# Second attention: five of a projection group's eight products in one step, the rest one a step

### What does this kernel compute?

```python
def proj(W, bb):
    return (x @ W.T + bb).reshape(b, s, NH, HD).transpose(0, 2, 1, 3)
Q, K, V = (proj(Wq, bq), proj(Wk, bk), proj(Wv, bv))
scores = jnp.einsum('bnqd,bnkd->bnqk', Q, K) / np.sqrt(HD)
attn = jax.nn.softmax(scores, axis=-1)
attended = jnp.einsum('bnqk,bnkd->bnqd', attn, V)
```

### What does the change do?

In the second attention the products of two groups are laid out over a block of 16 steps. Of the first group five products stand in the third step (index 2) and three in the next three steps, one each; the second group has one in each of the last eight. Before, a group took eight steps with 0, 0, 1, 1, 2, 1, 1 and 2 products. VectorE's operations on the weights go from 9 a half block to 11 in the first 20 half blocks and 8 after them, and its copy of a block's first group moves ahead of the last two of its half block. GpSimd's units are shared out anew between the loads of the projections' weights. The first attention keeps its order (the table is only written out over 16 steps).

```diff
-PROJECT_AT = [(), (), (0,), (1,), (2, 3), (4,), (5,), (6, 7)]
+PROJECT_AT = [[(0, c) for c in cs] for cs in ((), (), (0,), (1,), (2, 3), (4,), (5,), (6, 7))] * 2
+PROJECT_AT = PROJECT_AT[:8] + [[(1, c) for _, c in cs] for cs in PROJECT_AT[8:]]
+PROJECT_BY_RECIP = [[], [], [(0, c) for c in range(5)], [(0, 5)], [(0, 6)], [(0, 7)], [], []] + [[(1, c)] for c in range(8)]
+LOAD_AT = [0, 0, 3, 15, 28, 38, 47, 57]
...
             if layer == 1:
-                for u in range(11 * (hp - 2) - 8 if hp > 2 else 0, 11 * (hp - 2) + 3):
+                for u in range(*LOAD_AT[hp - 1:hp + 1]):
                     prep.gpsimd_unit(g, u)
...
-            for u in range(58, len(prep.units)):
+            for u in range(LOAD_AT[-1], len(prep.units)):
...
                 if h % 2 == 0 and h >= 2:
                     weigh(h // 2 - 1)
-                advance(units, 7)
-                if h < 56:
+                rest = 9 if h < 20 else 6
+                if h % 2 == 0 and h < 56:
+                    advance(units, rest - 2)
                     qk_copy(8 + h)
+                    advance(units, 2)
+                else:
+                    advance(units, rest)
+                    if h < 56:
+                        qk_copy(8 + h)
...
                 if g < NSTEP - 64:
-                    for c in PROJECT_AT[g % 8]:
-                        qk_project(8 + g // 8, c)
+                    for d, c in (PROJECT_AT, PROJECT_BY_RECIP)[layer][g % 16]:
+                        qk_project(8 + g // 16 * 2 + d, c)
```

### What does the profiler show before the change?

The page is one execution under the profiler, slowest core; times in us unless marked ns, Lnnn a source line. Parts: engine busy times, 40 slices in busy tenths (PEclk is TensorE's granted clock), DMA queues, the critical chain, the costliest instruction groups (busy, mean ns, idle before and its releaser), DMA issues. The chain is left out here.

```text
span 2415.4 us, 43089 instructions; the slowest of 8 cores (2397.8 to 2415.4 us)
## 1 busy us (share of the span) xinstructions
PE 2077.0 (86%) x13024; PEld 812.4 (34%) x13024; DVE 1899.4 (79%) x2585; ACT 1549.8 (64%) x1948; POOL 371.5 (15%) x312
## 2 busy tenths in 40 slices
PE   3489999999998399989999999998874998989998
PEld 1243333333322134432333222222332444444444
DVE  4769999999999368756676999992565788888876
ACT  1239999999999234438888888888553333333332
POOL 1000000000000000002222333331321222222221
PEclk9899999999999799999999999999897999999999
DMA  9360222022100922213323563432774010001010
GB/s 181 112 131 1 44 44 44 2 43 43 35 1 1 122 70 82 76 51 79 83 75 93 124 140 114 114 106 54 234 222 110 18 36 28 26 36 36 20 35 27
DMA packets 119132, 174.66 MB, mean 72 GB/s; under 512 B 71392, under 2 KB 75488, under 8 KB 118768
## 3 DMA queue, kind: packets, MB, share of 16 engines
q1 hardware_dynamic: 79584, 148.84, 21.0%
q0 software_dynamic: 39328, 23.08, 7.0%
HBM read 136.11 MB, written 44.70 MB: 75 GB/s over the span
## 5 line engine op out<-in xcount | busy, mean ns | idle before, releaser
L588 DVE TENSOR_TENSOR a_msk<-a_psS,a_emask 128x1024 f32<-128x1024 f32 x512 | 588.9, 1216 | 33.4 <-ACT a_ebf L675 18.2
L675 ACT ACTIVATE a_ebf<-a_msk 128x1024 bf16<-128x1024 f32 x512 | 523.4, 1050 | 30.7 <-DVE a_msk L588 12.7
L680 ACT ACTIVATE a_ebf<-a_psS 128x1024 bf16<-128x1024 f32 x512 | 503.0, 1027 | 47.5 <-PE a_psS L751 38.3
L750 PE MATMUL a_psS<-a_qb,a_kb 64*128 64x512 bf16 x1024 | 393.9, 385 | 70.4 <-ACT a_ebf L680 41.6
L761 PE MATMUL a_pA<-a_ebf,c_v_all 128*64 128x512 bf16 x1024 | 397.6, 388 | 17.1 <-ACT a_ebf L675 16.6
L762 PE MATMUL a_pA<-a_ebf,c_v_all 128*64 128x512 bf16 x1024 | 399.1, 390 | 0.0
L751 PE MATMUL a_psS<-a_qb,a_kb 64*128 64x512 bf16 x1024 | 397.3, 388 | 0.0
L767 PE MATMUL a_pB<-a_ebf,c_ones 128*64 128x512 bf16 x1024 | 391.7, 383 | 0.0
L766 PE MATMUL a_pB<-a_ebf,c_ones 128*64 128x512 bf16 x1024 | 389.9, 381 | 0.9 <-ACT a_lsum L664 0.4
L720 PE MATMUL a_pj<-c_u_fm,c_wqk 128*64 128x512 bf16 x960 | 333.2, 395 | 15.9 <-ACT a_kb L627 4.5
L722 PE MATMUL a_pj<-c_u_fm,c_wqk 128*64 128x512 bf16 x960 | 334.9, 396 | 0.0
(11 more groups left out here) (164 smaller groups left out, 3225.5 us busy)
## 6 DMA issues: line engine op xcount, KB each, us to landing
xs<-r_xt SPq DMA_DIRECT2D x32, 512.0 KB, 3.0
a_emask<-a_gtab SPq DMA_DIRECT2D x16, 992.0 KB, 10.4
p_wch<-f_wd SPq DMA_DIRECT2D x32, 352.0 KB, 4.1
p_wch<-f_wg SPq DMA_DIRECT2D x22, 512.0 KB, 5.0
p_wch<-f_wu SPq DMA_DIRECT2D x22, 512.0 KB, 4.6
r_xt<-x SPq DMA_DIRECT2D x16, 512.0 KB, 4.2
r_xt<-xs SPq DMA_DIRECT2D x16, 512.0 KB, 4.3
f_xt<-xs SPq DMA_DIRECT2D x16, 512.0 KB, 3.6
```

Of the source, the lines that this page charges most:

```text
L588: v.tensor_tensor(m3, p3, e3, ALU.mult).then_inc(mk, 1)
L675: s.activation(out=ebf[g % NE][:], in_=msk[g % NM][:], func=AF.Exp).then_inc(ex, 1)
L680: s.activation(out=ebf[g % NE][:], in_=psS[g % 2][:], func=AF.Exp, scale=np.float32(0.125)).then_inc(ex, 1)
L750: pe.matmul(psS[g % 2][:, 0:512], k[0:64, ksl], q[0:64, qsl], start=True, stop=True, tile_position=(0, 0))
```

### What were the times without the change?

| what | before |
|---|---|
| time, median of 3 runs (lowest to highest) | 2413.43 us (2411.59 to 2418.66) |
| profiled execution: its time; span of the slowest core | 2417.27 us; 2415.4 us |
| busy over the span: PE, DVE, ACT, POOL | 86%, 79%, 64%, 15% |
| 1270 to 1340 us, second attention: PE, DVE, ACT busy; granted TensorE clock | 64.87, 52.03, 62.32 us; 1.00 |
| 1480 to 1550 us, second attention: PE, DVE, ACT busy; granted TensorE clock | 64.05, 64.88, 61.72 us; 1.00 |

### Did it help?

The kernel now needs 1.1% less time.

| what | before | after |
|---|---|---|
| time, median of 4 runs (lowest) | 2414.16 us (2411.59) | 2389.03 us (2387.55) |
| ratio of after to before, 95% interval | | 0.9892 [0.9871, 0.9912] |
| profiled execution: its time; slowest span | 2417.27; 2415.4 us | 2390.45; 2388.6 us |
| 1480 to 1550 us: PE, DVE, ACT busy; granted clock | 64.05, 64.88, 61.72 us; 1.00 | 67.69, 64.24, 65.60 us; 1.00 |
| second attention, first to last Exp of the reciprocals | 583.17 us | 558.79 us |

By the medians the change made the kernel 25.1 us faster. In the profiled executions the second attention became 24.4 us shorter (last line of the table, each on the core that its profile is of).

The account below looks back on a forecast made before the run. It took TensorE to set the pace in the second attention, interrupted by ScalarE's reciprocals. 27 blocks x 0.87 us = 23.5 us, plus 1 to 2 us from VectorE's respread, gave 2389 us, range 2382 to 2401.

Parts of the forecast that it names:

- 27 blocks: Second attention, blocks with projections: each falls from 18.96 to about 18.1 us, 27 x 0.87 = 23.5 us in all.
- TensorE sets the pace, and a product costs 0.22 us: Second attention, while projections run: a step takes 0.87 us without a product, 1.31 us with two, so 0.22 us each.
- The five products fit into the 2.6 us that ScalarE holds TensorE up: Between two exponentials at ScalarE's Ln and Exp: scores, five products and weighted sums need about 1.96 us of 2.6 us.
- the wait that the profile lists: TensorE's scores wait for the exponentials, 1.26 us once a block; 0.87 us of moved work leaves about 0.4 us.
- It is the place that counts: At ScalarE's Ln and Exp: four products, 0.87 us, move from TensorE's busy steps into its wait of 1.26 us.
- The respread of VectorE's steps pays a little more, 1 to 2 us: Late second attention, VectorE busy 64.88 of 70 us: more slack against copy waits (2.0 us in three), gaining 1 to 2 us.
- the count: VectorE in the second attention: 16 steps a block in place of 18 should give it more slack.
- The strongest way to slower: A copy behind ten VectorE steps, 1 us late once a block: 28 us lost, about 2418 us; chance of slower 0.03.

### Why was the prediction right?

The time came out at 2389.03 us, where 2389 was forecast; ratio 0.9892 [0.9871, 0.9912]. **The main cause is that four more of TensorE's products a block stand where TensorE waits for ScalarE's reciprocals**: a block of 16 steps fell from 18.96 to 18.09 us. For 27 blocks I had forecast 23.5 us; together these blocks became 23.2 us shorter in the profiled executions, of 24.4 us in the whole second attention and 25.1 us between the medians.

- *TensorE sets the pace, and a product costs 0.22 us.* Right: the block lost just four products, 4 x 0.22 = 0.87 us.
- *The five products fit into the 2.6 us that ScalarE holds TensorE up.* Right: the third step of a block lasted 2.60 us with one product and lasts 2.60 us with five. Its wait fell from 1.28 to 0.58 us; I had forecast 0.4, because I took the 0.87 us off the wait that the profile lists. The step had more room than that: 2.60 us less the 1.09 us of a step with one product is 1.51 us, and 1.51 - 0.87 leaves 0.64.
- *It is the place that counts.* This was argued from the wait; a run showed it. With the five products at the sixth step, outside the reciprocals, and all else but the order of that group's other three products as in the change, the block was 18.96 us again and the ratio 0.9984 [0.9961, 1.0007].
- *The respread of VectorE's steps pays a little more, 1 to 2 us.* This step failed in kind. By itself the respread gave 0.9990 [0.9963, 1.0017], nothing measurable; but without it the moved products gave 1.0031 [1.0003, 1.0059], no gain either. So it isn't an extra on top of the move but a condition of it. The first and the second group of products in a block share one buffer, and in the new layout the second begins at the ninth step in place of the eleventh, so VectorE's copy of the first has to be done two steps earlier. With the products moved alone, TensorE waited 24.3 us over the stage for late copies, all of them of the first group, against 2.3 us in the whole change. That the total still came out to the microsecond has luck in it: the 1 to 2 us were added for a respread that by itself gave nothing measurable.
- *What in the respread does that.* I had pointed at the count, 16 VectorE operations on the weights a block in place of 18. It is the place of one copy, that of the first group, ahead of the last two of these operations in its half block (eight steps of TensorE). With that earlier copy and the old count the ratio was 0.9900 [0.9878, 0.9921], the whole gain within the intervals; with the new counts and each copy last in its half block it was 0.9994 [0.9980, 1.0007], nothing.
- *The strongest way to slower: copies late by 1 us in each block would eat the gain.* That was the true danger, and the kernel with the products moved alone is it: its copies were up to 3.4 us late. I had put it at ten VectorE operations ahead of a copy, which in the change is the copy of the second group. It was the copy of the first group, in the block followed seven operations and 8.3 us behind VectorE's multiplication by the reciprocals, while TensorE wants the buffer for its next group.

Late copies cost more than their wait. With the products moved alone, TensorE had nothing to do in a wait of 3.43 us; in the 4 us in which that wait ended the granted clock was 0.50, the 1.2 GHz level. Matmuls recorded at 0.38 to 0.40 us took 0.60 to 0.64 us, and a step with one product 1.96 us in place of 1.09. The Trainium skill, "TensorE: Matmul & The Clock Gate", section "What's actually happening", says that the clock has these two levels and that an idle TensorE falls to the lower; this trace agrees.

Left open: whether the other 0.58 us of the wait could be filled was not tried.

### What carries over to other kernels?

When an engine that sets the pace is held up at one fixed place by another's serial work, move independent work of its own there; here it cost nothing, as the step kept its length, which the trace shows directly (2.60 us before and after). Then follow the moved work's consumer: with one buffer and engines that keep their order, the copy behind the work must be done as much earlier as the next user of the buffer now starts, or the wait comes back at the buffer (24.3 us here). Ask not only whether the consumer's engine has room, but what stands ahead of that one instruction in its order.

### What did the runs show of the hardware?

A small VectorE operation can take microseconds while GpSimd is at work. The operation that forms the scales (L264, 128x64) has, over 1270 to 1640 us after the change, these durations (ns, shortest/median/longest):

```profile
L264 DVE SCALAR_TENSOR_TENSOR p_scale<-p_bm,p_floor x43: 209/217/3425, 1269.8 to 1602.6; 128x64 f32<-128x64 f32 x43
```

The long ones lie where GpSimd is at work. The operations come in pairs. Of the 21 pairs in this stretch, 18 took 0.47 to 3.56 us, and each of these ended 0.2 us behind the end of a GpSimd multiplication; the other three began after GpSimd had ended and took 0.35 us. By the program L264 waits only for VectorE's own operation before it, not for GpSimd. In the kernel with the new counts and the copies last, whose two L264 took 3.57 us from 1402.64 us on, GpSimd's timeline (its spans are rough) is

```profile
1399.54 2.72 POOL L293 TENSOR_TENSOR p_wqb<-p_q,p_scale 128x1024 bf16<-128x1024 bf16 x1 [13.21 <-DVE p_q L284]
1402.20 0.94 POOL L448 DMA_DIRECT2D c_wqk<-a_wqT  x1
1403.13 0.89 POOL L448 DMA_DIRECT2D c_wqk<-a_wkT  x1
1404.02 1.96 POOL L293 TENSOR_TENSOR p_wqb<-p_q,p_scale 128x1024 bf16<-128x1024 bf16 x1
```

The scales end at 1406.21 us, just behind GpSimd's operation (1405.98), and the copy that TensorE waits for comes next. The Trainium skill, "SBUF — State Buffer", section "🔬 SBUF: two separate sides", says that VectorE operations with two inputs in SBUF and GpSimd operations that read SBUF share a pair of ports, held for a whole instruction while the other blocks. L264 has two such inputs, and this trace agrees. Whether the issue of the loads takes part, during which L264 stood too, is not shown, and no run took GpSimd's work away.
